# Selective-scan mixer: seven of sixteen states weighed on ScalarE, the D term as a matmul, and a reordered start

### What does this kernel compute?

```python
delta = softplus(delta_r @ W_dt + b_dt)
A = -exp(A_log)
deltaA = exp(delta[..., None] * A)
dBu = delta[..., None] * Bm[:, :, None, :] * u[..., None]

def step(h, inp):
    dA_t, dBu_t, C_t = inp
    h = dA_t * h + dBu_t
    y_t = einsum('bdn,bn->bd', h, C_t)
    return (h, y_t)

ys = scan(step, 0, (deltaA, dBu, Cm))
y = ys + u * D
y = y * silu(res)
return y @ W_out
```

### What was edited?

Seven of 16 states are turned (2, 4, 6, 8, 10, 12, 14) instead of five (3, 6, 8, 11, 13). The term u*D is added to `y_pair` by a matmul with a diagonal matrix that GpSimd builds ahead, after state 5 of each 16, and VectorE keeps one product, gate times `y_pair`; it stands ahead of weighing step 16q instead of behind weighing step 16q+1. C with time on the partitions is made in `c_pair` ahead of the first spread of each batch, and no longer in `y_pair`. The second half's split of B and C moves from step 20 to step 0 on VectorE, and its ScalarE part from step 8 to ahead of step 2. Turned blocks are added to y with `is_transpose=True`.

```diff
@@ -45,7 +45,7 @@
 DT = DIN // P
 SCANS = B * DT * ST_N
 HRING = 4
-TURNED = (3, 6, 8, 11, 13)
+TURNED, THROUGH_AT = (2, 4, 6, 8, 10, 12, 14), 5
 
 
 def is_turned(k):
@@ -276,6 +276,7 @@
         wdt = sb("wdt", [P, DIN])
         alog = sb("alog", [P, DT, ST_N])
         c_col = sb("c_col", [P, B, KT, ST_N])
+        through = sb("through", [P, DT, P])
         wout = sb("wout", [P, DT, C])
         sel = sb("sel", [96, 2 * ST_N, P], BF16)
         cw1, cw2, cw3, cw4 = (sb(f"cw{j + 1}", [P, n]) for j, n in enumerate((P, P // 2, P // 4, 1)))
@@ -776,6 +777,9 @@
             g.tensor_copy(wx3[:, :, 96:104], wx[:, :, 0:RANK]).then_inc(s_("wx3_ready"), 1)
             ch.wait()
             pool.wait_ge(s_("wx3_ready"), 1)
+            for d in range(DT):
+                g.tensor_scalar(through[:, d, :], ident[:, :], biasT[:, D_ROW + d:D_ROW + d + 1], None, ALU.mult)\
+                    .then_inc(s_("wx3_ready"), 1)
             def rounding(q):
                 pool.wait_ge(s_("sp_c"), q + 1)
                 g.tensor_tensor(du[:, q, :], sp_w, du[:, q, :], ALU.add).then_inc(s_("sp_small"), 1)
@@ -1041,7 +1045,7 @@
 
             def copy_c_col(b):
                 act.wait_ge(s_("turned"), halves_turned(b * DT * ST_N))
-                sc.copy(c_col[:, b], y_pair[:, 0:KT * ST_N].rearrange("p (t n) -> p t n", t=KT))\
+                sc.copy(c_col[:, b], c_pair[:, 0:KT * ST_N].rearrange("p (t n) -> p t n", t=KT))\
                     .then_inc(s_("turned_weighed"), 1)
 
             def weigh_turned(k):
@@ -1058,6 +1062,9 @@
             decay(1)
             act.wait_ge(s_("bc_rest"), 2)
             bc_rows(1)
+            copy_c_col(0)
+            act.wait_ge(s_("bc_ready"), 1)
+            bc_part2(1)
             absolute(2)
             decay(2)
             absolute(3)
@@ -1072,12 +1079,11 @@
                     log_w(q + 1, sp_w)
                 if q + 1 < B * DT and n == 6:
                     one_minus(q + 1)
-                if k == 8:
-                    bc_part2(1)
-                if k % (DT * ST_N) == 4:
-                    copy_c_col(batch_of(k))
+                if k == DT * ST_N + 2:
+                    copy_c_col(1)
                 if is_turned(k - 2):
                     weigh_turned(k - 2)
+            weigh_turned(SCANS - 2)
 
             def copy_x3T(c):
                 act.wait_ge(s_("xT_done"), 3 * NCH + c + 1)
@@ -1481,27 +1487,22 @@
                     .then_inc(s_("hc_ready"), 1)
 
             def finish_y(q):
-                d = q % DT
                 dve.wait_ge(s_("y_added"), ST_N * (q + 1))
-                v.scalar_tensor_tensor(uu[:, q, :], uu[:, q, :], biasT[:, D_ROW + d:D_ROW + d + 1], y_pair[:, :],
-                                       ALU.mult, ALU.add).then_inc(s_("y_read"), 1)
-                dve.wait_ge(s_("y_read"), q + 1)
-                v.tensor_tensor(gate[:, q, :], gate[:, q, :], uu[:, q, :], ALU.mult).then_inc(s_("y_ready"), 1)
+                v.tensor_tensor(gate[:, q, :], gate[:, q, :], y_pair[:, :], ALU.mult).then_inc(s_("y_read"), 1)
 
             scan(0)
             for k in range(SCANS):
                 if k == 0:
+                    bc_split(1)
                     relu(2)
                 if k + 1 < SCANS:
                     scan(k + 1)
                 if k == 1:
                     relu(3)
+                if k >= ST_N and k % ST_N == 0:
+                    finish_y(k // ST_N - 1)
                 if not is_turned(k):
                     weigh(k)
-                if k == 20:
-                    bc_split(1)
-                if k >= ST_N and k % ST_N == 1:
-                    finish_y(k // ST_N - 1)
             finish_y(B * DT - 1)
             dve.wait_ge(s_("net_loaded"), NET_LOADS * 16)
             ch.mark(v.tensor_copy(gw3b[:, :], gw[2][:, 0:1].to_broadcast([32, P])))
@@ -1931,10 +1932,18 @@
             pe.wait_ge(s_("sp_relu"), 2)
             delta_in(2)
 
+            def turn_c(b):
+                for j in range(KT):
+                    ins = t.matmul(c_pair[:, j * ST_N:(j + 1) * ST_N], bc_parts[0:96, b * L + j * P:b * L + (j + 1) * P],
+                                   sel[:, ST_N:2 * ST_N, 0], start=True, stop=True)
+                ins.then_inc(s_("turned"), 1)
+                pe.wait_ge(s_("turned_weighed"), blocks_weighed(b * DT * ST_N))
+
             def spread_c(k):
                 at = k // (DT * ST_N) * L
                 if k % (DT * ST_N) == 0:
                     pe.wait_ge(s_("bc_ready"), batch_of(k) + 1)
+                    turn_c(batch_of(k))
                 for h in range(2):
                     ins = t.matmul(c_pair[:, h * CH:(h + 1) * CH], sel[:, ST_N + k % ST_N, :],
                                    bc_parts[0:96, at + h * CH:at + (h + 1) * CH], start=True, stop=True)
@@ -1947,25 +1956,22 @@
                     if j % 4 == 3:
                         ins.then_inc(s_("turned"), 1)
 
-            def turn_c(b):
-                for j in range(KT):
-                    ins = t.matmul(y_pair[:, j * ST_N:(j + 1) * ST_N], bc_parts[0:96, b * L + j * P:b * L + (j + 1) * P],
-                                   sel[:, ST_N:2 * ST_N, 0], start=True, stop=True)
-                ins.then_inc(s_("turned"), 1)
-                pe.wait_ge(s_("turned_weighed"), blocks_weighed(b * DT * ST_N))
-
             def add_turned(k):
                 for j in range(KT):
                     ins = t.matmul(y_pair[:, j * P:(j + 1) * P], hh[:, k % HRING, j * P:(j + 1) * P], ident[:],
-                                   start=False, stop=False)
+                                   start=False, stop=False, is_transpose=True)
                 ins.then_inc(s_("y_added"), 1)
+
+            def add_through(q):
+                pe.wait_ge(s_("wx3_ready"), 1 + DT)
+                for h in range(2):
+                    t.matmul(y_pair[:, h * CH:(h + 1) * CH], through[:, q % DT, :], uu[:, q, h * CH:(h + 1) * CH],
+                             start=False, stop=False)
 
             def add_y(k):
                 n = k % ST_N
                 if n == 0 and k > 0:
                     pe.wait_ge(s_("y_read"), k // ST_N)
-                if k % (DT * ST_N) == 0:
-                    turn_c(batch_of(k))
                 for h in range(2):
                     ins = t.matmul(y_pair[:, h * CH:(h + 1) * CH], ident[:], hh[:, k % HRING, h * CH:(h + 1) * CH],
                                    start=n == 0, stop=n == ST_N - 1)
@@ -1992,8 +1998,10 @@
                     add_turned(k)
                 else:
                     add_y(k)
+                if k % ST_N == THROUGH_AT:
+                    add_through(k // ST_N)
             for c in range(NCH):
-                pe.wait_ge(s_("y_ready"), DT * (c // 2) + DT)
+                pe.wait_ge(s_("y_read"), DT * (c // 2) + DT)
                 pe.wait_ge(s_("h_ready"), SCANS)
                 pe.wait_ge(s_("hc_ready"), spread_through(SCANS - 1))
                 for k in range(4):
```

### Where does the old version spend its time?

One profiled execution on the slowest core, in us unless ns is written; L12 is line 12 of the kernel. 1 busy time (PEld: TensorE's weight loads), 2 busy tenths in 40 slices (PEclk: granted clock), 3 DMA queues, 4 the chain that ended last, 5 costly groups with the idle time before them and its releaser, 6 DMA issues.

```text
span 896.0 us, 12962 instructions
## 1 busy us (share of the span) xinstructions
PE 762.2 (85%) x4020; PEld 339.4 (38%) x4020; DVE 702.8 (78%) x1113; ACT 532.9 (59%) x760; POOL 419.8 (47%) x539
## 2 busy tenths in 40 slices
PE   6369999999999999998899991977876978799883
PEld 3212222222222222236478871422533635356322
DVE  4589999999999999835811113887999999998667
ACT  3227778787777878663433230785754656363664
POOL 3625733333333333102676774117996969881000
PEclk9659999999999999996899996985988989999996
DMA  5631222222222223203023324025363444630131
GB/s 134 195 130 51 53 57 55 56 56 60 55 53 56 54 54 96 64 23 98 4 65 94 101 87 123 1 97 190 120 208 116 156 152 147 206 118 1 47 94 47
DMA packets 56669, 80.08 MB, mean 89 GB/s; under 512 B 18918, under 2 KB 34714, under 8 KB 56614
## 3 DMA queue, kind: packets, MB, share of 16 engines
q1 hardware_dynamic: 44028, 64.56, 23.6%
q0 software_dynamic: 9728, 11.59, 4.7%
q10 hardware_dynamic: 2858, 3.22, 1.1%
HBM read 63.49 MB, written 12.38 MB: 85 GB/s over the span
## 4 chain that ended last, share of the span: by engine, by line
PE 55%; DVE 16%; POOL 11%; issue 10%; ACT 4%; DMA 3%; SPq 1%; ACTq 0%; DVEq 0%; POOLq 0%
PE pair L1709 14%; PE pair L1634 14%; PE pair L1628 9%; DVE arena L1474 5%; POOL arena L806 4%; PE pair L1822 3%; POOL picked_d L753 3%; DVE arena L1480 3%; PE pair L1834 2%; POOL arena L738 1%; DVE arena L1213 1%; PE pair L1970 1%; PE pair L1767 1%; PE pair L1656 1%; DVE ln_stats L319 1%
## 5 line engine op out<-in xcount | busy, mean ns | idle before, releaser
L1213 DVE TENSOR_REDUCE arena<-pair 128x1 f32<-128x512 f32 x512 | 327.2, 685 | 19.8 <-PE pair L1630 14.6
L865 ACT ACTIVATE arena<-pair 128x1024 f32<-128x1024 f32 x256 | 248.2, 1021 | 88.9 <-PE pair L1634 88.9
L806 POOL TENSOR_TENSOR arena<-arena 128x1024 f32<-128x1024 f32 x64 | 149.4, 2355 | 68.3 <-DVE arena L1465 39.1
L1474 DVE TENSOR_TENSOR_SCAN arena<-pair,arena 128x1024 f32<-128x1024 f32 x64 | 144.1, 2277 | 0.6 <-POOL arena L806 0.3
L1709 PE MATMUL pair<-arena 128*32 128x512 f32 x1024 | 138.0, 611 | 0.6 <-ACT arena L865 0.6
L1634 PE MATMUL pair<-arena 99*128 99x512 bf16 x512 | 136.0, 388 | 2.1 <-DMA arena<-arena 2.0
L1628 PE MATMUL pair<-arena 64*128 64x512 bf16 x256 | 103.2, 403 | 21.5 <-DVE arena L1213 11.7
L1039 ACT ACTIVATE pair<-arena,alog 128x1024 f32<-128x1024 f32 x64 | 72.5, 1134 | 61.2 <-DVE arena L1474 61.2
L1630 PE MATMUL pair<-arena 64*128 64x512 bf16 x256 | 103.3, 404 | 0.0
L1970 PE MATMUL pair<-arena,ident 128*128 128x512 f32 x176 | 91.3, 645 | 10.1 <-DVE arena L1486 7.8
L632 POOL TENSOR_TENSOR arena<-arena 128x8 bf16<-128x8 f32 x32 | 6.3, 198 | 186.2 <-DVE arena L1216 186.2
(11 more groups left out here) (284 smaller groups left out, 1062.9 us busy)
## 6 DMA issues: line engine op xcount, KB each, us to landing
arena<-b_rows_d SPq DMA_DIRECT2D x64, 512.0 KB, 4.2
arena<-in_L_ffn_w SPq DMA_DIRECT2D x16, 256.0 KB, 3.2
arena<-q_parts_d SPq DMA_DIRECT2D x32, 96.0 KB
arena<-q_parts_d POOLq DMA_DIRECT2D x32, 96.0 KB, 2.3
arena<-k_parts_d SPq DMA_DIRECT2D x32, 96.0 KB
arena<-xT SPq DMA_DIRECT2D x12, 256.0 KB
head_out_d<-arena SPq DMA_DIRECT2D x124, 18.0 KB
picked_d<-zero ACTq DMA_DIRECT2D x4, 512.0 KB
```

The lines of the kernel that those rows point to most:

```text
L806: g.tensor_tensor(dBu[:, k % HRING, :], du[:, q, :], Bs[:, k % HRING, :], ALU.mult)\
L865: sc.activation(probs[:, kt % NPROB, :], st_pair[kt % 2][:, :], ACT.Exp, scale=SCALE)\
L1213: v.reduce_max(mx[:, mslot, n // 2, n % 2:n % 2 + 1], ring_bank[item % 3], AX).then_inc(s_("ring_read"), 1)
L1474: v.tensor_tensor_scan(hh[:, k % HRING, :], dA_pair[k % 2][:, :], dBu[:, k % HRING, :], 0.0, ALU.mult, ALU.add)\
```

### What were the times without the change?

| what | value |
|---|---|
| time of the profiled execution | 897.67 us |
| its span | 896.0 us |
| first scan step starts, last one starts | 605.0 us, 816.1 us |
| VectorE busy over the whole span | 702.8 us (78%) |
| TensorE busy over the whole span | 762.2 us (85%) |
| ScalarE busy, GpSimd busy | 532.9 us, 419.8 us |
| second C split, in the scan (L1436, L1437) | 2.2 us + 3.2 us on VectorE |
| twelve softplus products on GpSimd (L781, L786, L791, L795) | 7.0 + 7.1 + 7.0 + 7.1 us |
| twelve softplus functions on ScalarE (L984, L991, L996, L1000) | 3.1 + 3.1 + 3.1 + 3.3 us |

### What was predicted before the run?

VectorE was taken to bound the scan stage: savings of 9.6, some 7.6 and about 3 us, together -20 us, less +6.5 us given back, net -13.5 us, gave 885 us, with a range of 877 to 893 us.

### Did it help?

Change in run time: -1.5%.

The changed kernel took 882.23 us (median of 4 runs, 878.76 to 885.01) against 898.44 us before (median of 4, 891.93 to 898.62); the ratio is 0.9846, 95% interval 0.9812 to 0.9881. The profiled execution has a span of 881.4 us against 896.0.

What follows compares the result with a forecast made beforehand.

Steps and rivals of the forecast that it cites:

- eight weighings and the work on y leave VectorE: Scan stage, VectorE: eight weighings removed, 9.6 us, and u*D + y with its gate product cut to one product, some 7.6 us.
- the split only moves: Scan stage, VectorE: the split of B and C changes place only, with no saving counted for it.
- some 3 us of the waits ahead of weighings would be hidden: Of VectorE's 7.1 us idle ahead of weighings, about 3 us, from C by time and late reads of y, is hidden.
- The charges: Scan stage: time given back through softplus functions, the earlier read of y and GpSimd's load, together +6.5 us.
- Softplus functions ahead of a weighing: ScalarE in the scan: where a softplus function precedes a turned step's weighing, the slack is gone, about 3 us in all.
- GpSimd as the next bound: Scan stage: GpSimd needs 47 us per 16 steps, hardly less than VectorE's new 48 us, costing about 2 us.
- GpSimd's 68.3 us of waiting: GpSimd waits 68.3 us on VectorE, so VectorE's savings shorten the span until GpSimd binds.
- The early read of y: VectorE in the scan: reading y one step earlier waits on the last addition, 0.5 us three times.
- a turned step fits under two scans: Scan stage: a turned step's spread is done 3.6 us after its transposes began, under two scans (4.5 us), some 0.6 us spare.
- The rival: TensorE at half clock: 28 turned steps each overrun two scans by about 0.9 us, about 904 us; slower by over 1%: 0.06.

### Why was the prediction right?

The forecast was 885 us in a range of 877 to 893, and the kernel took 882.23. The main cause is the one that it named: VectorE bounds the scan, and the change takes 18.4 us of its own instructions out (9.3 us of weighings, 7.5 us at y, 1.6 us in the split) while its waits rise by only 2.2 us. The stretch from the first scan to the last product with the gate fell from 221.2 to 205.8 us, and the rest of the execution together moved by 0.7 us.

- That eight weighings and the work on y leave VectorE, put at 9.6 and 7.6 us, was right: 9.3 and 7.5 us.
- That the split only moves was wrong by 1.6 us: its copy took 2.24 us at step 20 and 0.67 us at its new place. At both places it ended 0.28 us after the GpSimd product that ran when it began; the gain is luck of timing.
- That some 3 us of the waits ahead of weighings would be hidden was right in size: at the starts of the two batches VectorE waited 5.2 us for TensorE before (3.64 and 1.54) and 2.1 after (1.41 and, ahead of a scan, 0.64). Another 1.1 us, behind the split's old place, went uncounted.
- The charges, 6.5 us in all, were wrong in their parts. Softplus functions ahead of a weighing were put at 3 us and cost 1.1. GpSimd as the next bound was put at 2 us, and VectorE waited 0.2 us for it; the forecast read GpSimd's 68.3 us of waiting as slack, of which 39.1 lay ahead of its first product. Inside the stretch GpSimd's slack was 29.2 us and is 12.9 now. The early read of y was put at 1.5 us and cost 1.4. The diagonal matmul was given no charge and cost 3.0 us of waits, since its 1.88 us stand in TensorE's order ahead of the spread for step 7. Waits at the first relu or split and behind the last scan grew by 1.2 us, uncharged.
- That a turned step fits under two scans was right: apart from the first steps of the scan, the softplus steps, the matmul's step and the last one, no weighing waited. (Its 4.5 less 3.6 us leave 0.9 us to spare, not the 0.6 that it wrote.)
- The rival, TensorE at its half clock through much of the stage, did not come: the granted clock was 0.50 over the first 20 us of the scan, and 0.97 of full speed over 665 to 818 us.

Charges less hidden waits were 3.5 us in the forecast and 2.2 us in the traces. That the two lie so close is in part luck: parts too dear and parts left out cancelled.

What the prediction did not see is that the parts do not add. It priced each as a term of its own, and counted as instructions and waits, before against after, such terms do sum to the result. But undone one at a time they are worth 36 us, not 15: with five states turned again the stretch is 6.7 us longer, with u*D + y on VectorE 14.7 us longer, and with the old order (C by time, split and read of y back at their old places) 14.7 us longer. Seven turned states alone bring 2.5 us, with the matmul in the old order 0.6 us, and with the new order but without the matmul 0.7 us. The new order alone and the matmul alone, in the kernel before, were not run.

Two things tie them together. The first is the product of gate and y with both operands in SBUF: it ended 1.09 us after GpSimd's run of products had stopped, however long that took. It was 2.0 us on average in the middle of the kernel before, 2.7 us with seven states turned, and 5.0 us with the new order as well; with y left in PSUM and every operation kept, it was 1.22 us each time, and the stretch fell by 11.9 us. The Trainium skill's page "SBUF — State Buffer", in "Who interferes with whom", states that a VectorE instruction with two SBUF inputs contends with a GpSimd instruction that reads SBUF, and that one with at most one SBUF input, outside the modes that use two ports, does not; the trace agrees for this product, with 4.50 to 5.25 us against 1.22. The same page of the Trainium skill, in "SBUF: two separate sides", gives the shared ports to whichever instruction starts first, for that whole instruction, while the other blocks. Here VectorE's product began at 666.51 us, within one GpSimd product, and also stood through the next, which began at 668.33 us; so the end of the instruction that was ahead of it did not let it through, and the measurement decides.

The second is the read of y. In the old order VectorE reads a finished block behind the weighing of the next block's second step, and TensorE can add that block's first step only then. In the kernel before, TensorE idled 3.90 us for this at the first block end and took 3.78 us for the addition, and VectorE did not wait: it came to the scan that reuses the added step's buffer 5.9 us after the read. With seven states turned, D on TensorE and the old order it came there 2.2 us after the read. TensorE had again idled (3.83 us), was granted 0.50 of its clock behind that (the lower of its two levels) and took 3.78 us, so VectorE waited 1.77 us ahead of that scan and 1.47 ahead of the next weighing. The three block ends have 9.7 us of such waits, against 1.4 us with the new order; in all VectorE waited 25.6 us instead of 12.9, which is 12.7 of the 14.7 us.

One size stays open: what two more turned states are worth in time. The stretch says 6.7 us, the medians 2.7 us with overlapping intervals (3.4 us against the kernel with ordinary matmul adds), and the parts outside the scan vary by as much as the difference.

### What carries over to other kernels?

When instructions leave the bounding engine, look up what the saved time would run into next: here seven turned states alone took 9.5 us of weighings off VectorE and shortened the scan by 2.5 us, and the rest came back as waits on TensorE and GpSimd until y was read earlier and kept in PSUM. On VectorE, beside a GpSimd that multiplies SBUF tiles back to back, give a product of two tiles at most one SBUF operand: 1.22 us here, against 4.50 to 5.25. A small matmul put into a busy order costs what it delays behind it: 1.88 us of TensorE became 0.74 us of VectorE's wait each time, although TensorE was not the bound.

### What did the runs show of the hardware?

- A VectorE product of two SBUF tiles (128 x 1024, f32) took 1.23 us with GpSimd idle and 4.50 to 5.25 us beside GpSimd products of 2.3 us each. It got through only when GpSimd's run of products stopped, not at the next boundary between two of them.
- Not every such instruction waits so long. The split's subtraction (32 x 1024, also two SBUF tiles) took 1.22 us with GpSimd idle and 3.25 us in the scan, where it ended 1.08 us after the one GpSimd product that ran when it began; in the changed kernel the next GpSimd product had begun by then and took 3.27 us instead of 2.35. What decides which of the two goes first is not shown. The two rows of the changed kernel (start, us):

```profile
610.87 3.25 DVE L1443 TENSOR_TENSOR arena<-expand,zero 32x1024 bf16<-32x1024 f32 x1
...
613.05 3.27 POOL L810 TENSOR_TENSOR arena<-arena 128x1024 f32<-128x1024 f32 x1
```

- The split's copy of 32 x 1024 bf16, with one SBUF input, took 0.42 us with GpSimd idle, 0.67 us at step 0 and 2.24 to 2.38 us at step 20. In the scan it ended 0.28 us after the GpSimd product that ran when it began, in all eight kernels.
- Four 128 x 512 f32 matmul passes took 3.78 us at a granted TensorE clock of 0.50, behind 3.83 us in which TensorE had idled, and 1.88 us at 1.00.
- Transposing blocks back into y in transpose mode took 1.04 us for a step, as ordinary f32 matmuls 1.95 us, and neither showed in the time.
